# Packing a vision tower's constants into wide arrays, with one wait per stage

### What is the reference?

```
t   = patches of 16x16 from x and four shifted copies of x, 3840 values each
h   = layernorm(t) @ proj_weight.T + proj_bias          # class token put ahead
h   = h + decay_attention(layernorm(h))                 # mask 0.99^(i-j), no softmax
...
# block 0: 12 heads with softmax, then 8 experts, top 2, gelu
h   = h + attention(layernorm(h) * ln1_g + ln1_b)
h   = h + moe(layernorm(h) * ln2_g + ln2_b)
# block 1: rotary heads with a sink, then 8 experts, top 1
h   = h + rezero * attention(layernorm(h) * norm_scale + norm_bias)
h   = h + moe(h)
```

### What was edited?

The count tables become one array of 128 whole rows, laid out on the host and not broadcast by the transfer. The constants of the decay stage go into one array `pack_a` of 128 rows, those of heads, routing and experts into `pack_b`; small rows and spot vectors are put together too. The third semaphore is split into `decay_in` and `heads_in`. Pixel tiles are 112 rows in memory (one row of padding), as are the head pads. The fold moves from ahead of the first token product to the end of the decay stage, into the banks `ps`, and its scaling moves from GpSimd to ScalarE.

```diff
+RP = R + 1
...
+PACK_A = 2 * 3 * D + 4 + D + R
+PACK_LAYER = 2 * 3 * D + 3 * D + 2 + 2 + 2 * D + 2 * EXPERTS + D
+PACK_B = 2 * HD + 2 * PACK_LAYER + 2 + 2 + HC + 1 + 2 * EXPERTS + EXPERTS * EXPERTS + TILES + FILLS + max(BLOCKS)
...
-        count = w2_room.take([R, KT])
-        rootcount = w2_room.take([R, KT])
+        counts = w2_room.take([128, 2, KT])
+        count, rootcount = counts[0:R, 0], counts[0:R, 1]
...
-        w_a = sb("w_a", [KD, 2, 3 * D])
...
+        w_a = room_a.take([KD, 2, 3 * D])
...
-        xin = [w2_room.take([R, KT]) for _ in range(2)]
+        xin = [w2_room.take([RP, KT]) for _ in range(2)]
...
-        first_loads = [(count[:], a["c_count"].partition_broadcast(R)), (ident[:], a["c_ident"]),
-                       (rootcount[:], a["c_rootcount"].partition_broadcast(R))]
-        tok_loads = [(gsh[:], a["gsh"]), (bsh[:], a["bsh"])]
+        first_loads = [(ident[:], a["c_ident"]), (counts[:], a["c_counts"])]
+        tok_loads = [(pack_spots[:], a["pack_spots"])]
         tok_loads += [(wsh[:, s], a["wsh"][:, s]) for s in range(5)]
-        tok_loads += [(roles[:], a["c_roles"]), (clsrow[:], a["cls_tok"]), (tokbias[:], a["tok_bias"])]
-        rest_loads = [
-            (w_a[:], a["L0_attn_W_qkv"].rearrange("(c p) n -> p c n", p=KD)), (bqk_a[:], a["attn_bqk"]),
-            (bv_a[:], a["attn_bv"].partition_broadcast(R)), (decay[:], a["c_decay"]), (masks[:], a["c_masks"])]
+        tok_loads += [(pack_rows[:], a["pack_rows"])]
+        decay_loads = [(masks[:], a["c_masks"]), (pack_a[:], a["pack_a"])]
+        heads_loads = [(pack_b[:], a["pack_b"])]
         for p in range(2):
-            rest_loads += [(qkpad[p][:], a["c_pads"]), (vone[p][:], a["c_vone"])]
...
+            heads_loads += [(qkpad[p][:], a["c_pads"]), (vone[p][:], a["c_vone"])]
...
-            for dst, src in rest_loads:
-                sp.dma_start(dst, src).then_inc(rest_in, 16)
+            for dst, src in decay_loads:
+                sp.dma_start(dst, src).then_inc(decay_in, 16)
+            for dst, src in heads_loads:
+                sp.dma_start(dst, src).then_inc(heads_in, 16)
...
+            def fold(l):
+                w = W[l]
+                act.wait_ge(shift_mm, l + 1)
+                for c in range(2):
+                    nc.scalar.activation(w["qkv"][0:KD, c], w["qkv"][0:KD, c], ACT.Copy, scale=w["gain"][:, c:c + 1]
+                                         ).then_inc(gain_folded, 1)
...
             decay_attention(pair(PAIRS - 1), tail())
             decay_attention(tail())
+            act.wait_ge(heads_in, HEADS_IN)
+            fold(0)
+            fold(1)
             heads(0)
...
             pixels(pair(0))
-            pool.wait_ge(rest_in, REST_IN)
-            fold(0)
-            fold(1)
             tokens(pair(0))
...
             dve.wait_ge(pads_set, PADS)
-            dve.wait_ge(rest_in, REST_IN)
+            dve.wait_ge(decay_in, DECAY_IN)
...
             decay_attention(tail(), previous=pair(PAIRS - 1))
+            dve.wait_ge(heads_in, HEADS_IN)
+            sinks_scaled = st.did(V.tensor_scalar(sinks, sinks, HD ** 0.5, None, ALU.mult))
+            st.after(sinks_scaled)
...
+            for l in range(2):
+                dve.wait_ge(shift_mm, l + 1)
+                V.tensor_tensor(W[l]["qkv"][KD:KB, 0, 0:2 * D], ps[l][KD:KB, 0, 0:2 * D], W[l]["bqkv"][KD:KB, 0:2 * D],
+                                ALU.add).then_inc(bias_folded, 1)
...
-            pe.wait_ge(rest_in, REST_IN)
+            pe.wait_ge(decay_in, DECAY_IN)
             pe.wait_ge(masks_cast, 4)
-            fold(0)
-            fold(1)
-            pe.wait_ge(bias_folded, 4)
-            pe.wait_ge(gain_folded, 4)
             tokens(pair(0))
             with pe.Fori(0, PAIRS - 1) as i:
                 decay_attention(pair(i), pair_after(i))
             decay_attention(pair(PAIRS - 1), tail())
+            pe.wait_ge(heads_in, HEADS_IN)
+            pe.wait_ge(A["h0_done"], TILES)
+            fold(0)
+            fold(1)
             decay_attention(tail())
+            pe.wait_ge(bias_folded, 4)
+            pe.wait_ge(gain_folded, 4)
             heads(0)
```

More of the change, by code:

```diff
@@ L50 @@
 PER_PASS = (8,)
+PACK_A = 2 * 3 * D + 4 + D + R
+PACK_LAYER = 2 * 3 * D + 3 * D + 2 + 2 + 2 * D + 2 * EXPERTS + D
+PACK_B = 2 * HD + 2 * PACK_LAYER + 2 + 2 + HC + 1 + 2 * EXPERTS + EXPERTS * EXPERTS + TILES + FILLS + max(BLOCKS)
+PACK_ROWS = 2 * R + 2 * D
 def rows(t):
@@ L85, in build @@
         ident = sb("ident", [128, 128])
+        pack_a = sb("pack_a", [128, PACK_A])
+        pack_b = sb("pack_b", [128, PACK_B])
+        room_a, room_b = Room(pack_a[:]), Room(pack_b[:])
+        pack_rows = sb("pack_rows", [1, PACK_ROWS])
+        room_rows = Room(pack_rows[:])
+        pack_spots = sb("pack_spots", [TP, 2, 5, TC])
         identb = sb("identb", [K1, K1], BF16)
@@ L89, in build @@
         causal_k = sb("causal_k", [K1, HC, R], BF16)
-        decay = sb("decay", [R, R])
         w2 = sb("w2", [128, FB, EXPERTS, D])
         w2_room = Room(w2[:].rearrange("p b e n -> p (b e n)"))
-        count = w2_room.take([R, KT])
-        rootcount = w2_room.take([R, KT])
+        counts = w2_room.take([128, 2, KT])
+        count, rootcount = counts[0:R, 0], counts[0:R, 1]
         w1 = sb("w1", [128, 2, EXPERTS, FF])
         wsh = w1[0:TP].rearrange("p c e n -> p (c e n)")[:, 0:5 * TC * D].rearrange("p (s c d) -> p s c d", s=5, c=TC)
-        gsh = sb("gsh", [TP, 5, TC])
-        bsh = sb("bsh", [TP, 5, TC])
+        gsh, bsh = pack_spots[:, 0], pack_spots[:, 1]
         etok = w2_room.take([TP, TC, D])
-        clsrow = sb("clsrow", [1, D])
-        tokbias = sb("tokbias", [1, D])
+        roles = room_rows.take([1, 2, R])
+        clsrow = room_rows.take([1, D])
+        tokbias = room_rows.take([1, D])
         tokrow = sb("tokrow", [1, D])
-        roles = sb("roles", [1, 2, R])
         base = sb("base", [R, D])
-        w_a = sb("w_a", [KD, 2, 3 * D])
[L110 to L113, removed]
+        w_a = room_a.take([KD, 2, 3 * D])
+        bqk_a = room_a.take([KD, 4])
+        bv_a = room_a.take([R, D])
+        decay = room_a.take([R, R])
+        ropecos = room_b.take([R, HD])
+        ropesin = room_b.take([R, HD])
         W = []
@@ L116, in build @@
             W.append(dict(
[L117 to L121, removed]
-            ))
[L123 to L127, removed]
+                qkv=room_b.take([KB, 2, 3 * D]), bqkv=room_b.take([KB, 3 * D]),
+                gain=room_b.take([KD, 2]), shift=room_b.take([KD, 2]),
+                proj=room_b.take([KB, 2, D]),
+                gate=room_b.take([KD, 2, EXPERTS]),
+                b2=room_b.take([EXPERTS, D]),
+            ))
+        gain2 = room_b.take([KD, 2])
+        shift2 = room_b.take([KD, 2])
+        sinks = room_b.take([128, HC])
+        rezero = room_b.take([R, 1])
+        bs = room_b.take([R, 2, EXPERTS])
+        earlier = room_b.take([R, EXPERTS, EXPERTS])
+        valid = room_b.take([R, TILES])
+        fills = room_b.take([R, FILLS])
+        blockno = room_b.take([1, max(BLOCKS)])
         h = sb("h", [R, TILES, D])
@@ L138, in build @@
         gates = sb("gates", [R, TILES, EXPERTS])
-        earlier = sb("earlier", [R, EXPERTS, EXPERTS])
         e_store = sb("e_store", [128, 2 * H * R])
@@ L151, in build @@
         gatesT = sb("gatesT", [EXPERTS, T])
-        valid = sb("valid", [R, TILES])
         below = sb("below", [R, R], BF16)
         ones = sb("ones", [R, R], BF16)
-        fills = sb("fills", [R, FILLS])
-        blockno = sb("blockno", [1, max(BLOCKS)])
         keep = sb("keep", [R, TILES, EXPERTS], BF16)
@@ L199, in build @@
         rot2 = [x.take([R, 2 * H, HD]) for x in rooms1]
-        qkpad = slots("qkpad", [R, 2, H, HP])
+        qkpad = slots("qkpad", [RP, 2, H, HP])
         vone = slots("vone", [K1, H, HP])
@@ L220, in build @@
         tok_in = sem("tok_in")
-        rest_in = sem("rest_in")
+        decay_in = sem("decay_in")
+        heads_in = sem("heads_in")
         etok_done = sem("etok_done")
@@ L339, in build @@
[L339 to L352, removed]
@@ L353, in build @@
-        FIRST_IN, TOK_IN, REST_IN = (16 * len(x) for x in (first_loads, tok_loads, rest_loads))
+            heads_loads += [(qkpad[p][:], a["c_pads"]), (vone[p][:], a["c_vone"])]
+        FIRST_IN, TOK_IN, DECAY_IN, HEADS_IN = (16 * len(x) for x in (first_loads, tok_loads, decay_loads, heads_loads))
         @block.sync
@@ L447, in load_pixels @@
             def load_pixels(p, t):
-                at = slice(t * R, (t + 1) * R) if isinstance(t, int) else bass.ds(t * R, R)
+                at = slice(t * RP, (t + 1) * RP) if isinstance(t, int) else bass.ds(t * RP, RP)
                 act.dma_start(xin[p][:], a["x"][at, :]).then_inc(x_in[p], 16)
@@ L543, in _ @@
                 load_pixels(p, p + 2)
-            act.wait_ge(rest_in, REST_IN)
             with act.Fori(0, PAIRS - 1) as i:
@@ L597, in decay_attention @@
                 tokens(following)
```

(59 more changed lines are left out.)

### What does the profiler show before the change?

How to read it: one execution, slowest core, us unless ns; L and a number is a source line. 1 busy time by engine, 2 the same in 40 slices (tenths; PEclk the granted TensorE clock), 3 DMA queues, 4 the chain that set the end, 5 groups by cost and what they waited for, 6 DMA issues and landing times.

```text
span 880.7 us, 12614 instructions
## 1 busy us (share of the span) xinstructions
PE 600.2 (68%) x4406; PEld 476.9 (54%) x4407; DVE 333.7 (38%) x888; ACT 209.1 (24%) x430; POOL 176.3 (20%) x168
## 2 busy tenths in 40 slices
PE   0170676878699986408999996009999763999920
PEld 0130366767477765306777775007787552777720
DVE  0260155664356544302333332334656441233310
ACT  0000021110044444003444441004343210444400
POOL 0100333332101110660000001851111014000051
PEclk9995698776599995558999999559999655999975
DMA  6532971010340000121111110249400001111111
GB/s 130 132 109 56 276 162 45 23 46 13 88 129 2 1 1 1 38 47 32 36 36 36 36 36 27 51 89 240 133 1 2 1 7 45 31 36 36 31 35 58
DMA packets 49744, 51.39 MB, mean 58 GB/s; under 512 B 11564, under 2 KB 42528, under 8 KB 49706
## 3 DMA queue, kind: packets, MB, share of 16 engines
q1 hardware_dynamic: 39892, 40.20, 17.4%
q0 software_dynamic: 8448, 5.59, 2.8%
q10 hardware_dynamic: 1368, 5.12, 1.6%
HBM read 38.67 MB, written 12.09 MB: 58 GB/s over the span
## 4 chain that ended last, share of the span: by engine, by line
PE 59%; POOL 11%; SPq 10%; DMA 6%; DVE 6%; issue 6%; ACT 1%; POOLq 0%; DVEq 0%; ACTq 0%
PE pm L1138 27%; PE ps L1138 22%; SPq L362 6%; PE pm L1141 5%; POOL xs L639 5%; POOL w L646 5%; PE ps L1141 5%; SPq L360 3%; DMA w<-in_x 3%; DMA xs<-xall,slot 1%; DMA w<-ys,slot 1%; POOL small L575 1%; ACT qT L428 0%; DMA xb<-xs 0%; ACT vone L428 0%
## 5 line engine op out<-in xcount | busy, mean ns | idle before, releaser
L1138 PE MATMUL ps<-w,xbT 97*128 (+1 forms) x344 | 123.1, 501 | 1.8 <-DVE xbT L1025 0.9
L646 POOL DMA_INDIRECT w<-ys,slot x33 | 46.1, 1396 | 269.4 <-DMA ys<-scratch 259.9
L536 ACT ACTIVATE e_store<-ps 128x384 f32<-128x384 f32 x86 | 42.2, 491 | 219.1 <-PE ps L1138 219.1
L1138 PE MATMUL pm<-w,scratch 128*128 x516 | 91.1, 326 | 2.3 <-DVE scratch L1030 2.3
L1138 PEld LDWEIGHTS ps<-w,xbT 97*128 97x128 f32 (+1 forms) x344 | 63.9, 196 | 39.7 <-issue 6.8
L1138 PEld LDWEIGHTS pm<-w,scratch 128*128 128x128 f32 x516 | 82.9, 190 | 3.3 <-issue 2.7
L1141 PE MATMUL pm<-ident,xn 111*96 111x111 f32 (+1 forms) x66 | 13.5, 291 | 68.7 <-DVE xn L788 50.7
L428 ACT ACTIVATE xnT<-pm 96x222 f32<-96x222 f32 (+1 forms) x33 | 11.3, 341 | 187.8 <-PE pm L1141 187.8
L639 POOL DMA_INDIRECT xs<-xall,slot x33 | 44.9, 1360 | 54.8 <-DVE slot L976 45.3
L536 ACT ACT_TABLE_LOAD x43 | 55.2, 1283 | 1.0 <-issue 0.2
L1138 PE MATMUL pm<-qkv,xnT 96*111 96x384 f32 (+7 forms) x176 | 50.7, 433 | 0.9 <-ACT xnT L428 0.9
(11 more groups left out here) (169 smaller groups left out, 1018.3 us busy)
## 6 DMA issues: line engine op xcount, KB each, us to landing
w<-in_w SPq DMA_DIRECT2D x4, 2304.0 KB
w<-in_w SPq DMA_DIRECT2D x12, 768.0 KB
w<-in_x ACTq DMA_DIRECT2D x12, 416.2 KB
xb<-xs SPq DMA_DIRECT2D x43, 96.0 KB, 1.9
ys<-scratch SPq DMA_DIRECT2D x43, 96.0 KB, 1.6
w<-in_wsh SPq DMA_DIRECT2D x5, 720.0 KB
xs<-xb SPq DMA_DIRECT2D x1, 2496.0 KB, 9.7
xs<-xb SPq DMA_DIRECT2D x1, 1632.0 KB, 15.1
```

The costliest lines, as they stand in the source:

```text
L536: nc.scalar.activation(hb[:, half * HALF:(half + 1) * HALF], ps[0][:, half, 0:HALF], ACT.Gelu).then_inc(m["gelu_done"], 1)
L646: nc.gpsimd.indirect_dma_start(out=back[0:rows(t), j, t, :], out_offset=None, in_=ys[l], in_offset=at).then_inc(back_in[t], 16)
L1138: return nc.tensor.matmul(dst, lhsT, rhs, start=first, stop=last, skip_group_check=True)
```

### How fast was the old version?

| what | before |
|---|---|
| profiled execution, its own time | 882.5 us |
| its span | 880.7 us |
| PE busy | 600.2 us (68%) |
| DVE busy | 333.7 us (38%) |
| ACT busy | 209.1 us (24%) |
| POOL busy | 176.3 us (20%) |
| chain that ended last: PE | 59% |
| chain: POOL | 11% |
| chain: SyncE's queue (SPq) | 10% |
| chain: DMA | 6% |
| queue q1: packets, MB | 39892, 40.20 |

### What did the forecast say?

The prediction took TensorE to set the end over most of the span, but in the first 100 us the engines wait for constants. Its terms, 36.7 + 12 - 4 + 2 = 47 us saved, gave 831 us, range 816 to 846.

### Did it help?

The edit saved 6.1% of the run time.

The changed kernel takes 821.04 us (median of 4 runs, 818.53 to 825.91) against 877.08 us in the same comparison: a ratio of 0.9386 with a 95% interval of 0.9304 to 0.9468. The profiled execution after took 822.12 us, its span is 820.3 us; that of before was 60.4 us longer. The trace of before is of one of its longer executions (882.5 us against the median of 877.08), so some 4 us of the differences between the two traces may lie in that execution and not in the change.

What follows compares the result with a forecast made beforehand.

Steps and rivals of the forecast that it cites:

- the wait for head constants: Before the decay stage, VectorE's 25.6 us wait for the last load on one semaphore goes with a wait per stage.
- the fold at the start: Folding both layers' head norms leaves the path ahead of the first token product: 11.1 us saved.
- The earlier token weights: Early loads: whole rows in place of broadcasts land the token weights at an estimated 34 us for 46.5, 12 us saved.
- the cost of the fold at the end: End of the decay stage: 6.51 us of matmuls, partly beside the tail's norm, and four small adds; 4 us on the path.
- the padded row: Pixel tiles of 112 rows may load faster; VectorE waited only 4.6 us for them after the start; 2 us counted.
- The way in which it might have been slower: Decay stage: pixel loads queue behind head constants, zero fill and expert weights, some 45 us, giving 886 us; slower 0.02.

### Why was the prediction right, and what in it was wrong?

The forecast was 831 us; the kernel took 821.04 for 877.08. Of the terms of its sum, the wait for head constants and the fold at the start were about right. The earlier token weights, the cost of the fold at the end and, by far, the padded row were put too small.

**Main cause.** The first token product starts 53.3 us earlier (48.50 for 101.77 us), for the most part because constants and pixels arrive sooner; 11.1 us of it are the fold, which comes back later for nearly 6. Two things bring the loads in time, and the kernel was timed without each. The first is the padded row of the pixel tiles: without it the changed kernel took 852.92 us, 31 us more. The second is that the decay stage no longer waits behind a long list of narrow loads: with the padded row but neither packing nor split the kernel took 858.63 us. For this, packing and splitting can stand in for each other. With the packed layout and the padded row, but one wait for all constants and the fold back at the start, the kernel took 826.34 us, against 879.71 for the kernel before on the same chip. With the split of the waits, the late fold and the padded row, but the old loads, it took 829.63 us, against 876.08. Without the padded row neither goes far, nor do both: the split and the late fold alone gave 855.2 us, and with the packing added 852.92. Not shown is whether the packed constants come sooner because they are fewer (16 loads in SyncE's lists for 47) or because each is spread over more DMA engines; no run changed one without the other.

**The wait for head constants (25.6 us): the size was right, the reason was one of two.** The prediction held that the wait goes because it is split by stage. With the packed loads, though, one wait for everything cost nothing: 822.17 us, with the first casts of the masks at 45.07 us right behind base, the result of the token bias product. The wait of before was one for SyncE's issuing. It issued its constants without a pause until 87.6 us, and the last of them, issued at 86.76 us, was in at 89.2; the changed kernel has them all issued at 14.6 us. (The list on that semaphore has 34 loads, not about 40.) Only with the narrow loads is the split needed: added to pixel tiles of 112 rows, split and late fold took the old loads from 858.63 to 829.63 us.

**The token weights (12 us counted).** They landed at 29.16 us for 46.52: 17.4 us. The prediction gave the credit to whole rows in place of broadcasts. About half of it belongs to the padded pixel tiles (37.30 us in the kernel with the split, the late fold and padded tiles). The packed layout gave the rest, and no run tells which of its arrays did.

**The fold (11.1 us at the start, 4 us back at the end).** Put back at the start it took 11.1 us there again. At the end of the decay stage the transpose of the last, short tile comes 3.9 us later behind it (5.9 us for 2.0), and the small operations on VectorE that go with it take about 1.8 us more on the path, so it costs nearly 6 us. By the traces it is worth about 5 us net; the times (826.34 with the fold early, 822.17 with it late) agree, but their executions overlap.

**The pixel tiles of 112 rows (2 us counted) were the step that failed.** The prediction read their worth from the time that VectorE waited for them before, 4.6 us. But that wait shows only what the slow load cost while everything else was late too. The chain of the kernel before, the work that set its end, told more: it held 27.6 us of pixel loads. With 111 rows put back into the changed kernel it took 852.92 us, 31 us more: the second tile of the first pair landed at 39.66 us and moved the first token product to 62.31, and VectorE waited 13.3 us for pixels in the decay stage. In the kernel before, 112 rows alone gave 17 us (858.63 for 876.08), with the first token product at 84.67 for 101.77 us, since the other loads came through sooner. So the row is worth 17 us when it goes first and 31 us when it goes last; the worths of such parts don't add up.

**Where luck helped.** The split and the late fold stood in the sum with 32.7 us (36.7 less 4). Alone, with the old loads, they gave 24.5 us (855.2 for 879.71), because the slow pixel loads then came in the way. That the kernel still came 10 us below the forecast is owed to the padded row, for which the sum counted 2 us.

**The way in which it might have been slower** was that an early decay stage lets its pixel loads collide with the constants, the zero fill and the expert weights. That mechanism was real, and smaller than feared: with split, late fold and 111 rows a pixel load beside the expert weights took 32 us, against 12.64 us for a pair with the queues to itself, and VectorE waited 19.3 us for pixels in that stage (13.3 us with the packed layout and 111 rows). With the padded row no such wait above 0.3 us was left, with the old loads or the packed ones, and even without it the kernel was not slower than before.

**What the row does.** A load of 111 rows ends in 3 small packets and one of 112 rows in 16; a pair of tiles alone moved at up to 81 GB/s in the first case, over 12.5 us with 2.9 engines busy, and at up to 399 GB/s in the second, over 4.8 us with 9.8. The Trainium skill, page "DMA: Bandwidth & Descriptors", section "Why a DMA increments its semaphore by 16 and not by 1", says that each engine in a transfer closes it with an increment, and that the number of engines is the largest one up to 16 that divides the slowest dimension on both sides. For 111 that is 3 and for 112 it is 16; the trace agrees, with 3 and 16 small packets per load.

**From the first token product to the heads** it is 8.4 us shorter (126.5 for 135.0), although the fold's nearly 6 us were added. The padded row did that: with 112 rows alone in the kernel before, this stretch took 123.3 us, 11.6 less, and with 111 rows put back into the changed kernel it took 142.8. VectorE's waits for pixels are 4.6 of the 11.6 us. How much of the rest is TensorE's clock stays open: the granted clock of the stretch was 0.77 before and 0.79 with the padded row alone, and no run held it fixed.

### What carries over to other kernels?

Count the rows of every load: one row of padding, from 111 to 112, was worth 17 to 31 us here. VectorE's waits in the profile before showed 4.6 us of it, the chain 27.6, so read both. Before splitting a wait, ask why its last load is late: here it was issued only at 86.76 us. A few wide transfers made the single wait free (822.17 us), while the split with the late fold alone left 34 us behind. When stages are started earlier, look at what their loads will then run beside, and measure parts of a change in both orders, since they hide one another.

### What did the runs show of the hardware that was not expected?

- A pair of loads of 111 rows kept 2.9 DMA engines busy and moved at 81 GB/s at most; a pair of 112 rows ended in 16 small packets per load, kept 9.8 engines busy and reached 399 GB/s.
- Slow transfers also hold the queue that issues others. The five loads of token weights, the same in both kernels, took SyncE 19.96 us to issue before and 2.31 us after. Pixel tiles of 112 rows alone, loads of ScalarE's queue, brought the 19.96 down to 8.72 us in the kernel before, while 111 rows put back into the changed kernel raised the 2.31 only to 2.95. The whole of SyncE's lists was issued by 87.6 us before, by 70.7 with 112 rows alone, by 28.7 in the changed kernel with 111 rows, and by 14.6 in the changed kernel.
